# Expert weight splits: an earlier start, a new table of places, shared experts summed in PSUM

## The edit

Pieces 0 to 3 of the first expert are loaded during the last attention window and split while the last attention products run (`slab` puts both halves of these in `wh`, `lands` turns the landing buffers accordingly). Two more pieces, (0, 5) and (1, 0), are split before the first hidden block. The two shared experts accumulate in the same PSUM banks, and one combine replaces two. `SPLITS` is new: the narrow experts at places 2, 4 and 6 hold two splits each, the wide ones at 1, 3 and 5 hold 9, 10 and 10. Two routing steps come one block earlier. In the attention, the loads of the square matrices are issued behind the transposes of the window, and are spread over two windows more.

```diff
-FIRST = 17
+FIRST = 19
...
-SPLITS = {0: {1: [(0, 5), (1, 0)], 3: [(1, 1)], 4: [(1, 2)], 5: [(1, 3)], 7: [(1, 4)]},
-          1: {1: [(1, 5)], 2: [(2, 0)], 3: [(2, 1)], 4: [(2, 2)], 5: [(2, 3)], 6: [(2, 4), (2, 5)], 7: [(3, 0)]},
-          2: {2: [(3, 1)], 3: [(3, 2)], 4: [(3, 3)], 5: [(3, 4)], 7: [(3, 5)]},
-          3: {1: [(4, 0)], 2: [(4, 1)], 3: [(4, 2), (4, 3)], 4: [(4, 4), (4, 5)], 6: [(5, 0)]},
-          4: {0: [(5, 1)], 3: [(5, 2)], 4: [(5, 3)], 5: [(5, 4)], 6: [(5, 5)], 7: [(6, 0)]},
-          5: {0: [(6, 1)], 2: [(6, 2)], 3: [(6, 3)], 4: [(6, 4)], 5: [(6, 5), (7, 0)], 7: [(7, 1)]},
-          6: {0: [(7, 2)], 2: [(7, 3)], 7: [(7, 4)]},
+SPLITS = {0: {1: [(1, 1)], 3: [(1, 2)], 4: [(1, 3)], 6: [(1, 4)], 7: [(1, 5)]},
+          1: {0: [(2, 0)], 1: [(2, 1)], 2: [(2, 2)], 3: [(2, 3)], 5: [(2, 4)], 6: [(2, 5), (3, 0)], 7: [(3, 1), (3, 2)]},
+          2: {4: [(3, 3)], 7: [(3, 4)]},
+          3: {0: [(3, 5)], 1: [(4, 0)], 2: [(4, 1)], 3: [(4, 2)], 4: [(4, 3)], 5: [(4, 4)], 6: [(4, 5), (5, 0)],
+              7: [(5, 1), (5, 2)]},
+          4: {4: [(5, 3)], 7: [(5, 4)]},
+          5: {0: [(5, 5)], 1: [(6, 0)], 2: [(6, 1)], 3: [(6, 2)], 4: [(6, 3)], 5: [(6, 4)], 6: [(6, 5), (7, 0)],
+              7: [(7, 1), (7, 2)]},
+          6: {4: [(7, 3)], 7: [(7, 4)]},
           7: {0: [(7, 5)], 2: [(8, 0)], 3: [(8, 1)], 4: [(8, 2)], 5: [(8, 3)], 6: [(8, 4)], 7: [(8, 5)]},
           8: {0: [(9, 0)], 2: [(9, 1)], 4: [(9, 2)], 5: [(9, 3)], 7: [(9, 4)]},
           9: {4: [(9, 5)]}}
+EARLY = 8
...
+        def lands(n):
+
+            return (n, 0) if n < 4 else ((n - 4) % PIECES, (n - 4) // PIECES + ((n - 4) % PIECES < 4))
...
-                return wh[:, n // PIECES, n % PIECES], wl[:, n // PIECES, n % PIECES]
+                pair = (wh, wl)[n // PIECES]
+                return pair[:, 0, n % PIECES], pair[:, 1, n % PIECES]
...
+                if n == NG - 1:
+                    split_t(NG)
+                    load_piece(0, 0)
+                    load_piece(0, 1)
+                turn(n, 0)
                 if square is not None:
                     load_square(square)
-                turn(n, 0)
+
+            def load_piece(expert, n):
+                at = lands(n)[0]
+                k = n % PIECES
+                sp.dma_start(landing[at], wexp[expert, :, k * PIECE:(k + 1) * PIECE]).then_inc(s_wraw[at], 16)
...
+                window(n, n % 2, more_t=(n < NG - 2), more_n=(n < NG - 1), square=n // 2 if n < FIRST - 2 and n % 2 == 1 else None)
+            split_n(NG - 1)
+            load_piece(0, 2)
+            load_piece(0, 3)
             turn(NG - 1, 1)
-
-            def load_piece(expert, k):
-                sp.dma_start(landing[k], wexp[expert, :, k * PIECE:(k + 1) * PIECE]).then_inc(s_wraw[k], 16)
-
-            split_t(NG)
-            split_n(NG)
-            for k in range(4):
-                load_piece(0, k)
-            sp.wait_ge(s_xpl, 2)
-            sp.wait_ge(s_htl, DC)
-            load_piece(0, 4)
-            sp.wait_ge(s_norm, 3 * TB)
-            load_piece(0, 5)
-            for k in range(PIECES):
-                sp.wait_ge(s_wlo, k + 1)
-                load_piece(1, k)
+            for n in range(4, 2 * PIECES):
+                if n < 8:
+                    sp.wait_ge(s_wlo, n - 3)
+                elif n == 8:
+                    sp.wait_ge(s_xpl, 2)
+                    sp.wait_ge(s_htl, DC)
+                elif n == 9:
+                    sp.wait_ge(s_norm, 3 * TB)
+                else:
+                    sp.wait_ge(s_wlo, n - PIECES + 1)
+                load_piece(n // PIECES, n)
...
+            act.wait_ge(s_loN, 4 * NG)
+            for k in range(4):
+                split_hi(0, k)
             act.wait_ge(s_PV, 2 * NG)
-            split_hi(0, 0)
             for h in range(2):
                 act.wait_ge(s_pe, 7 + h)
                 nc.scalar.activation(t1h[:, 2 * h:2 * h + 2], cols(0)[:, 2 * h:2 * h + 2], ACT.Copy).then_inc(s_eva, 1)
-            split_hi(0, 1)
-            split_hi(0, 2)
+            split_hi(0, 4)
...
+            split_hi(1, 0)
+            split_hi(1, 1)
...
-                        if f > 0:
+                        if PIECES * f + k >= EARLY:
...
+            for b in range(TB):
+                split_lo(0, b)
+                accumulate(NG - 1, 1, b, final=True)
...
-            for k in range(2):
+            for k in range(2, 4):
...
-            split_lo(0, 2, 0, PIECE // 2)
+            split_lo(0, 4, 0, PIECE // 2)
...
-            split_lo(0, 3)
+            split_lo(0, 5)
             V.tensor_copy(t2[:], cols(6)).then_inc(s_ev, 1)
-            split_lo(0, 4)
+            split_lo(1, 0)
...
-            routing = {(0, 1): route_top, (0, 2): route_weights, (0, 3): rows_lo, (0, 6): route_order,
-                       (0, 7): route_mine, (1, 4): route_places, (3, 0): route_places_t}
+            routing = {(0, 1): route_top, (0, 2): route_weights, (0, 3): rows_lo, (0, 5): route_order,
+                       (0, 6): route_mine, (1, 4): route_places, (3, 0): route_places_t}
...
-                    need(dve, s_macc, TB * e)
+                    need(dve, s_macc, TB * e if e >= NS else 0)
                     V.scalar_tensor_tensor(macc[:, b], ps[:, bank, :], comb[:, b, col:col + 1], macc[:, b],
-                                           ALU.mult, ALU.add).then_inc(s_macc, 1)
+                                           ALU.mult, ALU.add).then_inc(s_macc, NS if e == NS - 1 else 1)
...
-                        else:
+                        elif e >= NS:
                             combine(e - 1)
...
-                        need(pe, s_macc, TB * e - (tokens[e] <= P))
+                        need(pe, s_macc, TB * e - (tokens[e] <= P) * (NS if e == NS else 1) if e >= NS else 0)
...
-                                  start=(b == 0 and h is hh and w == 0), stop=(b == HB - 1 and h is hl))
+                                  start=(b == 0 and h is hh and w == 0 and not 0 < e < NS),
+                                  stop=(b == HB - 1 and h is hl and e >= NS - 1))
...
-            routing = {(0, 5): count_rows, (1, 3): number_rows, (2, 4): turn_places}
+            routing = {(0, 4): count_rows, (1, 3): number_rows, (2, 4): turn_places}
```

More of the change, by code:

```diff
@@ L448, in _ @@
                     sp.dma_start(x1[:], tok_view(x)).then_inc(s_again, 16)
-                window(n, n % 2, more_t=(n < NG - 2), more_n=(n < NG - 1), square=n // 2 if n < FIRST and n % 2 == 1 else None)
+                window(n, n % 2, more_t=(n < NG - 2), more_n=(n < NG - 1), square=n // 2 if n < FIRST - 2 and n % 2 == 1 else None)
+            split_n(NG - 1)
+            load_piece(0, 2)
+            load_piece(0, 3)
             turn(NG - 1, 1)
-            def load_piece(expert, k):
-                sp.dma_start(landing[k], wexp[expert, :, k * PIECE:(k + 1) * PIECE]).then_inc(s_wraw[k], 16)
-            split_t(NG)
-            split_n(NG)
-            for k in range(4):
-                load_piece(0, k)
-            sp.wait_ge(s_xpl, 2)
-            sp.wait_ge(s_htl, DC)
-            load_piece(0, 4)
-            sp.wait_ge(s_norm, 3 * TB)
-            load_piece(0, 5)
-            for k in range(PIECES):
-                sp.wait_ge(s_wlo, k + 1)
-                load_piece(1, k)
+            for n in range(4, 2 * PIECES):
[9 more added lines that the diff above has]
+                load_piece(n // PIECES, n)
             sp.wait_ge(s_order, 1)
@@ L471, in _ @@
                 for k in range(PIECES):
-                    sp.wait_ge(s_wlo, PIECES * e - PIECES + k + 1)
-                    load_piece(routed + NS, k)
+                    sp.wait_ge(s_wlo, PIECES * e + k - PIECES + 1)
+                    load_piece(routed + NS, PIECES * e + k)
             for h in range(2):
@@ L602, in _ @@
             for n in range(1, FIRST):
-                window(n, n % 2, square=n - 1)
+                window(n, n % 2, square=n - 2 if 1 < n < FIRST - 1 else None)
             with act.Fori(FIRST // 2, (NG - 4) // 2) as i:
@@ L622, in split_hi @@
                     act.wait_ge(s_H if j < 4 else s_h2, HB * f + (4 if j == 4 else HB))
-                act.wait_ge(s_wraw[k], 16 * e + 16)
-                nc.scalar.activation(slab(n)[0], landing[k], ACT.Copy, scale=WSC).then_inc(s_whi, 1)
+                at, uses = lands(n)
+                act.wait_ge(s_wraw[at], 16 * uses + 16)
+                nc.scalar.activation(slab(n)[0], landing[at], ACT.Copy, scale=WSC).then_inc(s_whi, 1)
+            act.wait_ge(s_loN, 4 * NG)
+            for k in range(4):
+                split_hi(0, k)
             act.wait_ge(s_PV, 2 * NG)
-            split_hi(0, 0)
             for h in range(2):
@@ L636, in _ @@
                                      scale=1.0 / WSC).then_inc(s_zh, 1)
-            split_hi(0, 3)
+            split_hi(0, 5)
             root(2)
@@ L657, in _ @@
                 nc.scalar.activation(xTh[:, 2 * h:2 * h + 2], cols(6)[:, 2 * h:2 * h + 2], ACT.Copy).then_inc(s_xh, 1)
```

(13 more changed lines are left out.)

## The computation

```python
x = x + xattn(ctx, ctx, layernorm(x))                 # softmax over 25088 keys
y = layernorm(x)
x = x + y @ W1 + depthwise_conv(y, table) @ W2 + bias
y = layernorm(x)
ffn = lambda v, w1, w2, w3: silu(v @ w1.T) * (v @ w3.T) @ w2.T
out = sum(ffn(y, sw1[i], sw2[i], sw3[i]) for i in range(2))          # shared experts
out = out + sum(combine[:, e:e+1] * ffn(y, w1[e], w2[e], w3[e]) for e in range(8))   # top 2 of 8
x = x + out
```

## The kernel as it stood

| | |
|---|---|
| median of 3 runs | 815.19 us (814.94 to 816.96) |
| the profiled execution | 816.47 us, span 814.7 us |
| PE busy | 799.7 us (98%) |
| DVE busy | 674.0 us (83%) |
| ACT busy | 498.8 us (61%) |
| DVE low halves of weights (L912) | 118.6 us in 53 instructions |
| ACT high halves of weights (L624) | 98.8 us in 52 instructions |

### Profiler output for the unedited kernel

One profiled execution on the slowest core, in us unless ns is written; L12 is line 12 of the kernel. 1 busy time (PEld: TensorE's weight loads), 2 busy tenths in 40 slices (PEclk: granted clock), 3 DMA queues, 4 the chain that ended last, 5 costly groups with the idle time before them and its releaser, 6 DMA issues.

```text
span 814.7 us, 14974 instructions
## 1 busy us (share of the span) xinstructions
PE 799.7 (98%) x5710; PEld 477.5 (59%) x5710; DVE 674.0 (83%) x1084; ACT 498.8 (61%) x748; POOL 104.7 (13%) x120
## 2 busy tenths in 40 slices
PE   8999999999999999999999999999999999999997
PEld 7544444444444444444444444457777776878976
DVE  5988888888888878887888787579898988978984
ACT  4856656665666566656655665251666765876863
POOL 0313343334323321100000000000000000000000
PEclk9999999999999999999999999999999999999999
DMA  9998989889998878988888785330839787885810
GB/s 373 263 317 267 288 271 260 263 237 280 272 303 277 268 259 263 248 266 272 272 251 257 225 238 148 88 164 2 316 122 388 271 322 289 312 310 186 334 54 27
DMA packets 124137, 200.01 MB, mean 245 GB/s; under 512 B 106802, under 2 KB 107314, under 8 KB 109108
## 3 DMA queue, kind: packets, MB, share of 16 engines
q1 hardware_dynamic: 123652, 198.54, 75.1%
q10 hardware_dynamic: 432, 0.79, 0.3%
HBM read 173.09 MB, written 0.52 MB: 213 GB/s over the span
## 4 chain that ended last, share of the span: by engine, by line
PE 91%; DVE 4%; ACT 2%; DMA 2%; issue 1%; SPq 0%; DVEq 0%; ACTq 0%
PE ps L1262 30%; PE ps L1234 29%; PE ps L1424 15%; PE ps L1468 5%; PE ps L1451 2%; DMA pTl<-pl 1%; PE ps L1191 1%; ACT wh L624 1%; PE ps L1551 1%; PE ps L1311 1%; PE ps L1459 1%; PE ps L1401 1%; PE ps L1519 1%; PE ps L1297 0%; PE ps L1299 0%
## 5 line engine op out<-in xcount | busy, mean ns | idle before, releaser
L1262 PE MATMUL ps<-cNh,pTh 128*128 128x512 f16 x392 | 148.6, 379 | 1.2 <-DMA pTl<-pl 1.2
L1262 PE MATMUL ps<-cNh,pTl 128*128 128x512 f16 x392 | 148.6, 379 | 0.0
L1262 PE MATMUL ps<-cNl,pTh 128*128 128x512 f16 x392 | 148.6, 379 | 0.0
L534 ACT ACTIVATE alpha<-dm 128x1 f32<-128x1 f32 x56 | 11.4, 203 | 186.3 <-DVE dm L805 186.3
L793 DVE TENSOR_TENSOR cNl<-rawN,cNh 128x1024 f16<-128x1024 f32 x112 | 123.2, 1102 | 0.0
L810 DVE TENSOR_TENSOR pl<-prob,ph 128x896 f16<-128x896 f32 x56 | 61.2, 1093 | 70.5 <-ACT prob L540 70.5
L912 DVE SCALAR_TENSOR_TENSOR wl<-wraw,wh 128x2048 f16<-128x2048 f32 (+1 forms) x53 | 118.6, 2243 | 0.3 <-DVE comb L1069 0.3
L788 DVE TENSOR_TENSOR cTl<-rawT,cTh 128x896 f16<-128x896 f32 x112 | 117.3, 1089 | 0.1
L624 ACT ACTIVATE wh<-wraw 128x2048 f16<-128x2048 f32 x52 | 98.8, 1904 | 11.4 <-PE ps L1262 9.9
L525 ACT ACTIVATE cNh<-rawN 128x1024 f16<-128x1024 f32 x112 | 99.7, 941 | 0.4 <-PE ps L1262 0.4
L521 ACT ACTIVATE cTh<-rawT 128x896 f16<-128x896 f32 x112 | 99.6, 944 | 0.0
(11 more groups left out here) (248 smaller groups left out, 1276.3 us busy)
## 6 DMA issues: line engine op xcount, KB each, us to landing
wraw<-wexp_dram SPq DMA_DIRECT2D x60, 1024.0 KB, 6.0
rawT<-ctx_t_dram SPq DMA_DIRECT2D x28, 1792.0 KB, 7.4
rawN<-ctx_nat_dram SPq DMA_DIRECT2D x28, 1792.0 KB, 11.8
land<-wmats_dram SPq DMA_DIRECT2D x8, 512.0 KB, 12.8
wts<-wmats_dram SPq DMA_DIRECT2D x1, 1024.0 KB, 8.1
pTh<-ph SPq DMA_TRANSPOSE x56, 3.7
pTl<-pl SPq DMA_TRANSPOSE x56, 3.1
wts<-wmats_dram ACTq DMA_DIRECT2D x1, 512.0 KB, 6.9
```

Of the source, the lines that this page charges most:

```text
L1262: last = mm(psO[:, b, :], p[:, t, b * P:(b + 1) * P], k[:, par, t], start=(t == 0 and p is pTh and k is cNh), stop=(t == KT - 1 and p is pTl))
```

## A guess before measuring

PE was taken to bound the kernel nearly everywhere, with ACT and DVE setting the pace in narrow experts. Sum: -4.9 (place 2) + 1.6 (place 4) + 2.4 (place 6) - 0.8 (attention, middle stage) = -1.7, so 813.5 us, range 809.5 to 817.5.

## On the chip

Run time went up by 0.79%.

The kernel became slower: 822.64 us (median of 5 runs, 820.62 to 823.67) against 815.29 us. The ratio is 1.0079, with a 95% interval of 1.0063 to 1.0095. The profiled execution took 823.67 us, with a span of 821.9 us.

A forecast was written before the change was run, and what follows sets the result against it.

The forecast's parts named there:

- reordering the square loads: Attention: returns at most the 1.2 us lost to late transposes; attention and middle stage together about 0.8 us, a guess.
- The narrow expert at place 2 loses 5.8 us: Place 2: next expert's first product starts at 655.78, not 651.3, and takes 3.97 us, not 2.62; 4.9 us expected back.
- Four low halves of weights in the last two blocks of the wide experts: End of places 3 and 5: four splits, 9.0 us of DVE, against PE's 10.2 us; new wait about 2.7 us each.
- net 1.6 us at place 4 and 2.4 us at place 6: Cost of the new waits of about 2.7 us: +1.6 at place 4, about +2.4 at place 6, where none was.
- the loss of 1.2 us that it saw at place 4: Place 4 before the change: the next expert starts at 701.59 instead of 700.4, a loss called small.
- its slow case: DVE overruns at places 3 and 5, PE waits 4 us at each, clock drops, place 2 returns 4: about 818 us.
- The PSUM sum of the shared experts: Shared experts: sums in PSUM take work from DVE, none from PE; no time of its own in the sum.

## Review

### Why the prediction was wrong

The prediction said 813.5 us, within 809.5 to 817.5 us, and thought faster likelier than slower. Measured were 822.64 us.

The main cause of the loss is the new table of split places (which piece of weights is split behind which hidden block): with the old table in the changed kernel the time is 815.28 us, level with the kernel before. Within the table it is the last pieces split in each of the wide experts (256 tokens) at places 1, 3 and 5 of the order. The high half of the last one goes to a slab of the ring that the same expert's last `first` product still reads, so that ACT waits 1.6, 2.0 and 1.6 us for this product, ahead of that block's silu. And its low half stands with another in front of that block's hidden residual (the low half of its hidden values) on DVE. With ACT's half alone moved behind the block's own steps the time is 816.63 us (6.0 us less), with DVE's two low halves alone moved 819.39 us (3.2 us less), with both 814.45 us, at a ratio of 0.9982 to the kernel before.

Its steps, each with what came of it:

- PE bounds the attention, and reordering the square loads can return at most 1.2 us, of which the sum took 0.8 us for attention and middle stage together. Nothing came back that can be told from scatter. The last attention products begin between 517.5 and 519.7 us with the change and at 518.2 and 518.3 us without, and the middle stage took 60.64 us where it took 60.56.
- The narrow expert at place 2 loses 5.8 us, and 4.9 us come back. The places up to there became only 2.6 us shorter. The loss was sized too high: the prediction gave PE 7.6 us of work up to the next expert and left out 14 transposes for the routing (1.26 us). With the bubble gone this work took 9.01 us, so that the loss in the profiled execution was 4.4 us (3.05 us of bubble, 1.35 us of slow product). The step that failed is that nothing would hold up the block ahead of it: ACT's wait for the ring delayed the copies of the gathered rows behind it, and PE stood 1.9 us for them. That wait was not in the sum at all; 4.4 less 1.9 is 2.5 us. With ACT's half alone moved the wait is gone, but these places became only 0.3 us shorter, since DVE's pile of low halves was the next limit (a wait of 0.9 us). Nor is the slow product part of every execution: with the old table put back PE waited 2.4 us there, before the change 2.6, and yet the product took 2.62 us and not 3.97.
- Four low halves of weights in the last two blocks of the wide experts make DVE late, for a new wait of about 2.7 us at places 4 and 6. The waits came, at 3.0 and 2.7 us, but the agreement is partly chance. Without ACT's wait for the ring the pile makes 1.8 and 1.9 us; the ring adds the rest.
- These waits cost net 1.6 us at place 4 and 2.4 us at place 6. Measured were 3.8 and 4.5 us for the places 3 and 4, and 5 and 6. (By its own terms the second is +2.7, as nothing was lost there before; and of the loss of 1.2 us that it saw at place 4, PE's waits in the kernel before are 0.8.) Most of the missing piece is the clock. Behind the two waits PE was granted 0.62 of its clock (694.8 to 698.2 and 742.5 to 747.0 us): the `second` product and the `first` behind it took 1.99 + 1.48 us where 1.30 + 0.81 is usual, and 2.28 + 1.72 us where 1.30 + 0.93 is: 1.4 and 1.8 us more. The prediction had seen a product at low clock behind the old bubble, and yet put the clock into its slow case only. That case, waits of 4 us at both places with the low clock behind them, comes to about 820 us by its own terms, not to 818.
- The PSUM sum of the shared experts takes work from DVE and none from PE. So it was for it and the early loads and splits together. With the old table put back DVE was busy 192.1 us from 579 to 815 us, where it was 197.8 before, and the time was the same (ratio 0.9995). With the new table alone in the kernel before, three pieces stood behind block 1 of the first expert, PE waited 3.8 us for that hidden block, and the kernel took 826.85 us.

Two pages of the Trainium skill bear on this. "PSUM — Partial Sum Buffer", section Engine vs sequencer instructions, of the Trainium skill says that the queues of ScalarE, VectorE and GpSimdE are strict FIFO. The trace agrees for ACT: the silu of block 7 at place 3 began at 687.31 us, behind the split that had waited, though its product was done at 685.5. "Perfetto Trace Analysis", section Optimization Strategy, of the Trainium skill says that a gap that repeats on the engine that should be saturated can mean that there is not enough memory for the next tile, in the number of buffers or the size of tiles. The trace agrees in part: PE's gap repeats behind all three wide experts (1.9, 3.0 and 2.7 us), and an engine does wait for a buffer, but that is ACT, and moving the split behind the block's own steps ended this wait with the same 14 slabs.

### What to carry to other kernels

Work that is moved earlier is bounded by the ring it writes into: before moving it, write down which reader frees the slot of each piece, and never place a piece that waits for the current block ahead of that block's own steps on an in-order engine. Count a wait of the matmul engine with the slow products that may follow it, not by its length alone. A helper engine's spare time in a stretch is not enough to place work there; what counts is what stands behind that work in the engine's queue, and when PE wants it.

### What the runs showed of the hardware

The granted clock fell after waits as short as 1.9 us (0.58 over the next 4.1 us) and did not fall after another of 1.8 us in the same execution (1.00 over the next 4.4 us), nor after one of 1.9 us at place 2 with the change (1.00 from 642.8 to 656.0 us). Behind the waits at place 2 in the kernel before, 2.6 us in three pieces, it was 0.67; with the old table in the changed kernel, behind 2.4 us in three pieces, 1.00. This may be why one kernel's runs spread by some microseconds, which was not tested: those of the change lie from 820.62 to 823.67 us, and with ACT's half moved the profiled execution, with two such falls, took 820.27 us where the median is 816.63.
